# A transformer layer pair on eight cores: the first layer's feed-forward chunks start two slots ahead of the heads, its weights are unpacked in quarters, and v is made in the bank of the down product

### What does this kernel compute?

```python
xn = _layernorm(x)
s = attention(xn)      # 16 heads of 16, blocks causal, softmax, @ Wo.T + bo
Wg, Wu, Wd = (codes -> table of 16 fp4 values, times a scale per 32)   # MLP_DIM 2048
gate, up = xn @ Wg.T, xn @ Wu.T
gelu = tanh(0.79788 * (gate + 0.044715 * gate ** 3)) * gate * 0.5 + gate * 0.5
g = silu((gelu * up) @ Wd.T)
x = x + s * g
```

### What was edited?

The slots run from -2 to 17 and chunk f is in slot f - 2, so three chunks stand ahead of the first head (slot 1) and the last four slots have none. Each half unit becomes two quarters, twelve in all, loaded at most three at a time; GpSimd multiplies six of them by their scales and makes the low part of the late ones. v is made in the banks of the down product, after chunk 0's gate product. The maxima of heads 0 to 4 stand in slots -2 to 0. The high probabilities are all ScalarE's, and the low ones of heads 12 to 15 VectorE's. The silu's tanh, half of the output product and three quarters of the second half of o's split move ahead of the last head's weighted sum. Weights for the second layer are loaded into four buffers instead of two.

```diff
+STAGE, PIECE_BUFFERS = 1024, 4
+QUARTERS = 4
+QUART = MLP // QUARTERS
+QCHUNKS = NCH0 // QUARTERS
+FP4_SCALE = 4.0
+
+LOADS = 3
...
-        P_HI_ON_ACT = 12
+        P_LO_ON_POOL = 12
...
-        def probs_hi(eng, h):
+        def probs_hi(act, h):
+            act.wait_ge(exp_done, 3 * h + 3)
+            if h >= 2:
+                act.wait_ge(av_mm, h - 1)
+            act.activation(pT[:, h % 2, 0, :], ex[:, h % 2, :], ACT.Copy).then_inc(p_hi, 1)
+
+        def probs_lo(eng, h):
+            eng.wait_ge(p_hi, h + 1)
             eng.wait_ge(exp_done, 3 * h + 3)
-            if h >= 2:
-                eng.wait_ge(av_mm, h - 1)
-            if h < P_HI_ON_ACT:
-                ins = eng.activation(pT[:, h % 2, 0, :], ex[:, h % 2, :], ACT.Copy)
-            else:
-                ins = eng.tensor_copy(pT[:, h % 2, 0, :], ex[:, h % 2, :])
-            ins.then_inc(p_hi, 1)
-
-
-        def late_units(s):
-            return {0: [2], 4: [3], 6: [4], 8: [5]}.get(s, [])
-
-
-        FLAG = 2
+            eng.tensor_tensor(pT[:, h % 2, 1, :], ex[:, h % 2, :], pT[:, h % 2, 0, :], ALU.subtract).then_inc(p_lo, 1)
+
+
+        UNIT_SLOT = {-2: 2, -1: 3, 0: 4, 1: 5, 3: 6, 4: 7, 5: 8, 7: 9, 8: 10, 9: 11}
+        POOL_UNITS = (2, 3, 4, 5, 7, 10)
+
+        def unit_at(s):
+            return [UNIT_SLOT[s]] if s in UNIT_SLOT else []
+
+        def maxima_at(s):
+            return {-2: [0], -1: [1, 2], 0: [3, 4]}.get(s, [s + LEAD] if 0 < s < H0 - LEAD else [])
         LEAD = 4
-        STEPS = NCH0 + FLAG + 1
+        FIRST, STEPS = -2, H0 + 2
+        SILU_SLOT = FIRST + NCH0 + 1
+        BIAS_SLOT = 2
         NORM_FILL = 32
+        TAIL_FILL = 4
...
                 def load_codes(u):
-                    m, half = UNITS[u]
-                    cols = slice(half * HALF0, (half + 1) * HALF0)
-                    sp.dma_start(fp4.codes[m][:, cols], A[f"codes{m}"][:, cols]).then_inc(fp4_loaded[u], 16)
-                    sp.dma_start(fp4.scales[m][:, cols], A[f"scales{m}"][:, cols]).then_inc(fp4_loaded[u], 16)
+                    m, quart = UNITS[u]
+                    if u >= LOADS:
+                        sp.wait_ge(fp4_loaded[u % LOADS], 32 * (u // LOADS))
+                    cols = slice(quart * QUART, (quart + 1) * QUART)
+                    sp.dma_start(fp4.codes[m][:, cols], A[f"codes{m}"][:, cols]).then_inc(fp4_loaded[u % LOADS], 16)
+                    sp.dma_start(fp4.scales[m][:, cols], A[f"scales{m}"][:, cols]).then_inc(fp4_loaded[u % LOADS], 16)
...
                 w0 = A["wqkv0"].rearrange("(c p) n -> p c n", p=P)
+                load_codes(0)
                 sp.dma_start(qst[:, :, 0:2 * D], w0[:, :, 0:2 * D]).then_inc(qk_loaded, 16)
-                sp.dma_start(qst[:, :, 2 * D:3 * D], w0[:, :, 2 * D:3 * D]).then_inc(vo_loaded, 16)
-                sp.dma_start(ost, A["wo0"].rearrange("(c p) n -> p c n", p=P)).then_inc(vo_loaded, 16)
-                load_codes(0)
+                sp.dma_start(qst[:, :, 2 * D:3 * D], w0[:, :, 2 * D:3 * D]).then_inc(v_loaded, 16)
                 load_codes(1)
+                load_codes(2)
+                sp.dma_start(ost, A["wo0"].rearrange("(c p) n -> p c n", p=P)).then_inc(other, 16)
                 sp.dma_start(mine[:, :], A["mine"]).then_inc(other, 16)
                 sp.dma_start(bost, A["bo0"]).then_inc(other, 16)
                 stack(0)
-                load_codes(2)
+                for u in (3, 4, 5):
+                    load_codes(u)
                 stack(1)
-
+                for u in (6, 7, 8):
+                    load_codes(u)
                 maxima_in(0)
-                for u in range(3, len(UNITS)):
+                for u in (9, 10, 11):
                     load_codes(u)
...
+                    if i >= PIECE_BUFFERS:
+                        sp.wait_ge(a_lo, i - PIECE_BUFFERS + 1)
+                    sp.dma_start(stage[:, i % PIECE_BUFFERS, :], A["wqk1" if w == "wqk" else "wv1"][
+                        m * P:(m + 1) * P, 0:STAGE]).then_inc(a_loaded[i % PIECE_BUFFERS], 16)
...
+
+                def pool_weights(u):
+                    m, quart = UNITS[u]
+                    pool.wait_ge(byte_ready, u + 1)
+                    pool.wait_ge(scaled, POOL_UNITS.index(u) + 1)
+                    pool.wait_ge(w_ready, 2 * u)
+                    pool.wait_ge(w_hi, 2 * u - 2)
+                    shaped = (lambda ap: ap) if m < 2 else (lambda ap: ap.rearrange("p (j d) -> p j d", d=D))
+                    for nib in range(2):
+                        pool.tensor_tensor(w_full(u, nib), shaped(fp4.byte[:, nib, :].bitcast(FP8)),
+                                           shaped(fp4.scales[m][:, quart * QUART:(quart + 1) * QUART]),
+                                           ALU.mult).then_inc(w_ready, 1)
+
+                for s in range(FIRST, STEPS):
                     h = s - 1
-                    f = s - FLAG
-                    if 0 <= f - 1 < NCH0 - 1:
+                    f = s - FIRST
+                    for u in unit_at(s - 2):
+                        if s - 2 > FIRST:
+                            for nib in range(2):
+                                unit_lo(pool, u, nib)
+                    if 0 <= f - 1 < NCH0:
                         hidden_lo(pool, f - 1)
-                    if 0 <= h < H0:
-                        pool.wait_ge(p_hi, h + 1)
-                        pool.wait_ge(exp_done, 3 * h + 3)
-                        pool.tensor_tensor(pT[:, h % 2, 1, :], ex[:, h % 2, :], pT[:, h % 2, 0, :],
-                                           ALU.subtract).then_inc(p_lo, 1)
-                    for u in late_units(s - 1):
-                        unit_lo(pool, u, 0)
+                    if 0 <= h < P_LO_ON_POOL:
+                        probs_lo(pool, h)
+                    for u in unit_at(s):
+                        if u in POOL_UNITS:
+                            pool_weights(u)
+                        if s == FIRST:
+                            for nib in range(2):
+                                unit_lo(pool, u, nib)
...
-                for s in range(STEPS):
+                def project_v():
+                    pe.wait_ge(qkvo_lo, 2)
+                    for t in range(NT):
+                        mm = split_product(pe, FB[t // 2][:, (t % 2) * D:(t % 2 + 1) * D],
+                                           [[xT[:, a, c2, t * P:(t + 1) * P] for a in range(2)] for c2 in range(DC)],
+                                           [[wqkv[:, a, c2, 2 * D:3 * D] for a in range(2)] for c2 in range(DC)], True, True)
+                        if t % 2:
+                            mm.then_inc(v_mm, 1)
+
+                for s in range(FIRST, STEPS):
                     h = s - 1
-                    f = s - FLAG
-
-                    late = h % 4 == 0 and f >= 0
+                    f = s - FIRST
+
+                    late = h % 4 == 0 and f < NCH0
                     if 0 <= h < H0 and not late:
                         key_scores(h)
-                    if 0 <= f < NCH0:
+                    if f < NCH0:
                         hidden(0, f)
-                    if s == H0 + 1:
-
-                        weighted(h - 1)
+                    if s == FIRST:
+                        project_v()
                     if 0 <= h < H0 and late:
                         key_scores(h)
-                    if s + LEAD < H0:
-                        maxima_scores(s + LEAD)
+                    for m in maxima_at(s)[:1]:
+                        if m == 0:
+                            pe.wait_ge(raw_lo, 4)
+                        maxima_scores(m)
                     if s % 4 == 0 and 0 < s < H0:
                         maxima_rows(s // 4)
-                    if 0 <= f < NCH0:
+                    if f < NCH0:
                         hidden(1, f)
+                    for m in maxima_at(s)[1:]:
+                        maxima_scores(m)
+                    if s == 0:
+                        maxima_rows(0)
                     if s == TURN_STEP:
                         output_turn(0, s // 2 - 1)
-                        down(f - 1, range(NT))
+                    if f > NCH0:
+                        fill(GB, TAIL_FILL)
                     if 0 <= h - 1 < H0 - 1:
                         weighted(h - 1)
+                    if s == FIRST + 1:
+                        pe.wait_ge(v_lo, 2)
+                        for b in range(2):
+                            pe.matmul(FB[b][:, :], zeros[:, :], xT[:, 0, 0, :], start=True, stop=False,
+                                      skip_group_check=True)
+                    if 0 <= f - 1 < NCH0:
+                        down(f - 1, range(NT))
                     if s == STEPS - 1:
+
+                        def output_product(cc, i):
+                            for t in (2 * i, 2 * i + 1):
+                                mm = split_product(pe, X[i][:, (t % 2) * D:(t % 2 + 1) * D],
+                                                   [[oT[:, cc, a, tile_cols(t)] for a in range(2)]],
```

(196 more changed lines are left out.)

135 lines of the change are left out of this document (45 added, 90 removed).

### Where does the old version spend its time?

One profiled execution on the slowest core, in us unless ns is written; L12 is line 12 of the kernel. 1 busy time (PEld: TensorE's weight loads), 2 busy tenths in 40 slices (PEclk: granted clock), 3 DMA queues, 4 the chain that ended last, 5 costly groups with the idle time before them and its releaser, 6 DMA issues. The chain is left out here.

```text
span 375.3 us, 7353 instructions; the slowest of 8 cores (368.8 to 375.3 us)
## 1 busy us (share of the span) xinstructions
PE 316.1 (84%) x2767; PEld 210.6 (56%) x2767; DVE 298.4 (80%) x641; ACT 210.6 (56%) x368; POOL 192.2 (51%) x116
## 2 busy tenths in 40 slices
PE   5935469898699979999788998898999869997994
PEld 1421125455254445555357876676878767775883
DVE  5597956999999856788888789899988944869654
ACT  3653375595666766644476675555876715443221
POOL 6346448477558555722447456254577543756000
PEclk9975559999899999999999999899999989998999
DMA  8757750000002111300413321113243440550000
GB/s 200 201 148 235 174 219 2 2 3 0 2 1 70 44 59 58 114 2 0 110 42 112 100 72 57 59 58 104 83 167 86 111 139 13 176 169 16 0 2 28
DMA packets 15919, 30.36 MB, mean 81 GB/s; under 512 B 2137, under 2 KB 11227, under 8 KB 15884
## 3 DMA queue, kind: packets, MB, share of 16 engines
q1 hardware_dynamic: 15884, 29.89, 26.8%
HBM read 28.02 MB, written 1.84 MB: 80 GB/s over the span
## 5 line engine op out<-in xcount | busy, mean ns | idle before, releaser
L86 PE MATMUL bank<-s_xT,b_wffn 128*128 128x512 f16 x192 | 49.8, 401 | 4.8 <-DVE b_g L990 4.8
L1253 POOL TENSOR_TENSOR a_pn<-a_ex,a_pn 128x768 f16<-128x768 f32 x16 | 26.4, 1649 | 49.8 <-DVE a_pn L1536 49.8
L539 POOL TENSOR_TENSOR b_pT<-b_ex,b_pT 128x1280 f16<-128x1280 f32 x16 | 43.0, 2687 | 16.2 <-ACT b_pT L389 16.2
L1135 POOL TENSOR_TENSOR s_w<-s_stage_pieces,s_w 128x1600 f16<-128x1600 f32 (+2 forms) x13 | 39.6, 3045 | 17.3 <-ACT s_w L1126 16.8
L802 ACT ACTIVATE b_ex<-bank 128x512 f32<-128x512 f32 (+1 forms) x48 | 21.8, 526 | 29.1 <-PE bank L599 26.9
L86 PE MATMUL bank<-s_xo,s_w 128*128 128x256 f16 x300 | 36.7, 279 | 0.0
L377 POOL TENSOR_TENSOR b_hT<-b_gp,b_hT 128x512 f16<-128x512 f32 x15 | 21.6, 1441 | 28.7 <-ACT b_hT L808 28.7
L86 PEld LDWEIGHTS bank<-s_xo,s_w 128*128 128x128 f16 x300 | 30.0, 101 | 4.6 <-issue 0.4
L86 PEld LDWEIGHTS bank<-s_xT,b_wffn 128*128 128x128 f16 x192 | 17.6, 102 | 25.1 <-DVE b_g L990 5.7
L891 DVE CUSTOM_DVE_ANT_0 b_masked<-bank,b_causal 128x512 bf16<-128x512 f32 (+1 forms) x64 | 27.2, 484 | 3.4 <-PE bank L569 3.4
L569 PE MATMUL bank<-b_ks,b_qs 48*128 48x512 f16 (+1 forms) x64 | 16.8, 376 | 12.9 <-DMA b_ks<-qk_stacks 8.5
(11 more groups left out here) (229 smaller groups left out, 785.9 us busy)
## 6 DMA issues: line engine op xcount, KB each, us to landing
s_stage_pieces<-in_w SPq DMA_DIRECT2D x8, 800.0 KB, 4.4
fp_codes<-in_codes SPq DMA_DIRECT2D x6, 512.0 KB, 8.5
fp_scales<-in_scales SPq DMA_DIRECT2D x6, 512.0 KB, 10.7
s_stage_pieces<-in_w SPq DMA_DIRECT2D x4, 768.0 KB, 5.3
b_stage<-in_wqk SPq DMA_DIRECT2D x4, 512.0 KB, 4.3
s_stage_pieces<-in_wo SPq DMA_DIRECT2D x4, 512.0 KB, 3.7
s_stage_pieces<-in_wqk SPq DMA_DIRECT2D x4, 512.0 KB, 3.9
qk_stacks<-b_raw SPq DMA_DIRECT2D x12, 128.0 KB
```

The lines of the kernel that those rows point to most:

```text
L86: mm = pe.matmul(out, lhs[c][a], rhs[c][b], start=start and c == 0 and i == 0, stop=stop and c == n - 1 and i == 2, skip_group_check=True)
L539: pool.tensor_tensor(pT[:, h % 2, 1, :], ex[:, h % 2, :], pT[:, h % 2, 0, :], ALU.subtract).then_inc(p_lo, 1)
L1135: eng.tensor_tensor(lo, full, hi, ALU.subtract).then_inc(self.lo_done, 1)
L1253: pool.tensor_tensor(pn[:, n % 2, 1, :], ex[:, n % 2, :], pn[:, n % 2, 0, :], ALU.subtract).then_inc(pn_lo, 1)
```

### How long did it take before?

| what | kernel before |
|---|---|
| median of 3 runs | 376.99 us |
| the profiled execution's own time | 377.01 us |
| its span, slowest core (the others) | 375.3 us (368.8 to 375.3) |
| PE, weight loads, VectorE, ScalarE, GpSimd busy | 84%, 56%, 80%, 56%, 51% |
| bytes moved | 30.36 MB, mean 81 GB/s |
| first key scores of a head | 42.6 us |
| second layer's first product | 181.2 us |

### What did the forecast say?

Transfers bound the first layer until about 50 us, then TensorE and VectorE. Chunk 3 at 51 us, twelve 7.0 us slots, three of 4, then 14 put the gated product near 161, not 170.3: 377 less 9, 368.5 us (361.5 to 376.5).

### Faster or slower?

The edit cost 5.1% of the run time.

The changed kernel takes 394.8 us (median of 4 runs, 393.57 to 395.65) against 376.7 us: a ratio of 1.051, 95% interval 1.046 to 1.056. It is 18 us slower. In some executions the cores of one die show a lower granted clock and the time is longer; a ratio is formed without them, and can differ from the quotient of two medians by up to one per cent. Its slowest core (core 7, as before) spans 392.5 us, and the second layer's first product starts at 202.3 us instead of 181.2 us. So the loss lies in the first layer, 21.1 us of it on this core; the second takes 190.2 us there instead of 194.1.

The account below looks back on a forecast made before the run.

Parts of the forecast that it names:

- a slot's length of 7.0 us: First layer: each of the twelve slots between chunk 3 and chunk 15 lasts 7.0 us, putting the last up product at 135 us.
- the front waits for transfers and has room for three chunks: First layer until about 50 us: TensorE waits for transfers, so three of sixteen feed-forward chunks fit before the first head.
- chunk 3's up product: End of the filled front: estimated at 51 us, the start from which the twelve slots are counted.
- The first key scores: First head, behind the three chunks: estimated at 47 us instead of 42.6.
- the two reasons that the forecast gave: For later first key scores: nine units ahead of the first maxima's transfer; maxima of heads 0 to 4 laced with three chunks.
- The rest of the sum: End of first layer: three chunkless slots to the last key scores at 147 us, then about 14 to the gated product.
- three slots of 4: After the last up product: three slots without a chunk, estimated at 4 us each, bring the last key scores to 147 us.
- The second layer, forecast as unchanged: Second layer: starts from the first layer's end and keeps its length, so the first layer's whole gain reaches the time.
- The last subtraction: Gated product near 161 us instead of 170.3, taken as 377 less 9, giving 368.5 us.
- The strongest way to the other side: GpSimd's 8 us and more per slot and a first head beyond 50 us: time 380 us; chance of slower 0.13.
- the later start: First head: its key scores come at 47 us instead of 42.6, the price of the filled front.
- the fifteen steps: From the first head's key scores, forecast at 47 us, to the last head's, forecast at 147.

### Why was the prediction wrong?

The forecast was 368.5 us with a range of 361.5 to 376.5, faster; measured were 394.8 us, against 376.7 us before.

The main cause: the change sets a quarter unit's VectorE work between one chunk's last VectorE product and the next chunk's first, in slots 0 and 1 and in six of the slots 3 to 9. There it meets GpSimd's low parts, 2.6 us long for the probabilities. In two of these slots a VectorE multiplication of 0.69 us then takes 3.1, ScalarE's tanh and TensorE's next gate product wait 4.3 and 4.8 us behind it, and the slot takes 14.9 us; in a third, bit operations of 0.2 us take 1.2 and 2.6. With VectorE's work on the late units cut to one column the changed kernel took 376.0 us, with slots of 9.3 us in place of the 14.9, and with GpSimd's low probabilities cut to one column 378.2 us. As large a cut of VectorE's work in the kernel before left it at 376.1 us, though there a stall of another VectorE instruction took up part of the gain.

- The step that failed: a slot's length of 7.0 us, carried over from the kernel before to the twelve slots between chunk 3 and chunk 15. It measured (162.3 - 53.9) / 12 = 9.0 us, 24 us more in all. The 7.0 was an average over a placement in which these units cost next to nothing; their multiplications took at most 2.2 us there, against 1.2 undisturbed. The change redistributes just these units, and an average can't price that. Where VectorE's unit work was cut and GpSimd's kept, the slots lasted (142.1 - 53.9) / 12 = 7.4 us on core 7, and where GpSimd's low probabilities were cut and VectorE's work kept, 7.5: most of the 2.0 us comes from the meeting of the two.
- That the front waits for transfers and has room for three chunks was right: TensorE was busy 20.3 us between 20 and 50 us instead of 13.5, and chunk 3's up product came at 53.9 us, where 51 was forecast.
- The first key scores were forecast at 47 us and came at 50.8, 42.6 before. Of the two reasons that the forecast gave, the loads set ahead of the first maxima's transfer were not the one: that transfer was issued at 48.0 us, and the scores followed 2.8 us later, where it was 4.0 in the kernel before. The other holds: VectorE reads the maxima of heads 0 to 3 one by one between the chunks' products, from 35.6 to 47 us, where the kernel before read them in one go from 30.8 to 37.5. With chunk 0's up product moved ahead of them the scores came at 48.6 us, and the time stayed at 394.1 us.
- The rest of the sum held in parts: from the last key scores to the gated product it was 13.6 us, forecast as 14. From chunk 15's up product to the last key scores it was 15.8 us, forecast as 12 (three slots of 4). The second layer, forecast as unchanged, took 190.2 us instead of 194.1 on core 7. The last subtraction was not exact either: 377 less (170.3 - 161) is 367.7 us, not 368.5.
- The strongest way to the other side was named as GpSimd's load per slot and a first head beyond 50 us, with 380 us. The first head came at 50.8 us and the direction came so, but the mechanism didn't: with all late multiplications on GpSimd the kernel became faster, 390.2 us.
- Even without the stalls nothing is gained: 376.0 and 378.2 us, where 368.5 was forecast. On core 7 of the kernel with VectorE's unit work cut, the chunks end early (VectorE's last product of chunk 15 at 147.0 us, against 164.8 before), and the heads don't: the last key scores are at 156.2 us against 153.6, and the second layer starts at 182.2 against 181.2. The first head starts 8.1 us later than in the kernel before, and the fifteen steps from it to the last take 105.5 us instead of 111.0, which gives back 5.6 us of it. The forecast had 4.4 us for the later start and 100 us for the fifteen steps. So the end follows the heads, and early chunks alone don't bring it forward.

What stays open is the share of the clock. It was 0.77 between 80 and 110 us in the changed kernel and 1.00 with VectorE's unit work cut. Zero matmuls in the pauses raised it and left the time at 396.6 us, but part of them was load. So behind these stalls the clock falls as well, and what that adds to them isn't known.

### What carries over to other kernels?

Before work of one engine is moved, look at which instructions of the other engine run beside it in the new place, and not only at the busy shares: in the changed kernel both engines were below 85% busy in every stretch of 30 us from 50 to 170 us, and a 0.7 us instruction took 3.1. A slot's length measured over one placement need not hold for another; list the slots one by one and see which are long and why. And a stage that is filled earlier pays only as far as the chain that ends it starts earlier too, here the heads.

### What did the runs show of the hardware?

In the changed kernel a VectorE multiplication of two SBUF operands (0.69 us alone) took 3.09 us beside a GpSimd subtraction of SBUF operands that had begun 0.46 us ahead of it, and ended 0.54 us behind it; with that GpSimd instruction cut to 0.21 us it took 0.68. VectorE's products with one operand in PSUM kept 0.68 to 0.69 us beside GpSimd's instructions. It goes the other way as well: the GpSimd subtraction, 2.62 us elsewhere, took 3.01 where a VectorE multiplication had started first. A VectorE bit operation of 0.22 us took 1.20, 1.92 and 2.64 us beside GpSimd's low parts, and a VectorE instruction on 128x16 elements, 0.17 us by itself, took 2.43 us beside GpSimd's low probabilities in the kernel before with VectorE's unit work cut.

For the multiplication, the Trainium skill says why in "SBUF — State Buffer", section "Who interferes with whom": VectorE and GpSimd share a pair of ports, a VectorE instruction with two inputs in SBUF contends with a GpSimd instruction that reads there, and the one that comes second is blocked for the whole of the other. The trace agrees: 0.69 us became 3.09, with the end 0.54 us after GpSimd's, and GpSimd itself was the slower one, by 0.39 us, where VectorE had started first.

On core 7 of the changed kernel the granted clock fell from 1.00 to 0.50 in each of the two pauses of TensorE of 4.78 us. It was 0.50 from 54 to 70 us as well, although TensorE's pauses between 40 and 54 us were all below 1 us. From 60 to 70 us TensorE was busy all the time at 0.50; from 70 to 80 us the clock was 0.95.
